# Denominators copied from their bank to SBUF before the reciprocal, and a wait of its own for every tile of values, in an attention kernel

## The diff under test

VectorE copies the summed denominators from bank 7 to SBUF, into `vd[:, 684:912]`, and signals a new semaphore `s_dc`; the reciprocal then reads that copy. The range is overwritten by the product that follows the reciprocal. In step 3 TensorE waits for `s_dc` in place of `s_rc`, the semaphore of the reciprocal. Apart from that, the values of a step no longer wait once, at their first tile, for the last exponential of their step; each tile waits for its own exponential.

```diff
--- before.py
+++ after.py
@@ -182,7 +182,7 @@
         s_xl = [sem("s_xl0"), sem("s_xl1")]
         s_s, s_ex, s_v = sem("s_s"), sem("s_ex"), sem("s_v")
         s_ud, s_ue = sem("s_ud"), sem("s_ue")
-        s_vd, s_dd, s_rc, s_nt, s_o = sem("s_vd"), sem("s_dd"), sem("s_rc"), sem("s_nt"), sem("s_o")
+        s_vd, s_dd, s_dc, s_rc, s_nt, s_o = sem("s_vd"), sem("s_dd"), sem("s_dc"), sem("s_rc"), sem("s_nt"), sem("s_o")
 
         s_tx = [sem("s_tx%d" % i) for i in range(3)]
         s_xh, s_bo, s_xb, s_xbh = sem("s_xh"), sem("s_bo"), sem("s_xb"), sem("s_xbh")
@@ -503,7 +503,9 @@
 
             p, c = ci // NCH, ci % NCH
             e.wait_ge(s_dd, ci + 1)
-            e.reciprocal(out=vd[:, 456:684], in_=bank(7)[:, 0:228]).then_inc(s_rc, 1)
+            e.tensor_copy(out=vd[:, 684:912], in_=bank(7)[:, 0:228]).then_inc(s_dc, 1)
+            e.wait_ge(s_dc, ci + 1)
+            e.reciprocal(out=vd[:, 456:684], in_=vd[:, 684:912]).then_inc(s_rc, 1)
             e.wait_ge(s_rc, ci + 1)
             e.tensor_tensor(out=vd[:, 684:912], in0=vd[:, 0:228], in1=vd[:, 456:684], op=AL.mult
                             ).then_inc(s_nt, 1)
@@ -889,8 +891,8 @@
                                      Vp[:, v0 + 32 * q:v0 + 32 * q + 32], Pr[:, a:a + CW],
                                      start=(t == 0 and kb == 0), stop=(t == TPC - 1 and kb == 1),
                                      skip_group_check=True, tile_position=(0, 32 * q))
-                        if t == ts[0] and kb == 0 and q == 0:
-                            m._wait_ge(s_ex, TPP * p + TPC * c + ts[-1] + 1)
+                        if kb == 0 and q == 0:
+                            m._wait_ge(s_ex, i + 1)
                 for q in range(4):
                     a = 912 * (i % 6) + 456 * (q // 2) + CW * (q % 2)
                     kb = 2 * t + q % 2
@@ -945,7 +947,7 @@
                     tensor_values(e, n)
                 if k == 3 and n > BPC:
 
-                    e.wait_ge(s_rc, n // BPC)
+                    e.wait_ge(s_dc, n // BPC)
                 for (u, c0, c1) in STEPS[n]:
                     tensor_unit(e, u, c0, c1)
                 if k == 2 and n > BPC:
```

## The computation

```python
def _L0_attn_ref(x, w_v, b_v, w_wqk, b_wqk, w_qk, b_qk, w_out, b_out, w_pos_embedding, pos_embedding):
    # b = 2, L = 8192, DIM = 1024, h = 16 heads of 64, windows of ws = 64
    v = x @ w_v + b_v
    ...                                       # windowed attention: wout
    qk = x @ w_qk + b_qk
    q, k = jnp.split(qk, 2, axis=-1)
    q = _split_heads(q, h)
    k = _split_heads(k, h)
    vg = _split_heads(v, h)
    dots = jnp.einsum('bhid,bhjd->bhij', q, k)
    g_bias = pos_embedding[L - 1 - jnp.arange(L)]
    dots = dots + g_bias                      # depends on the key alone
    attn = jax.nn.softmax(dots, axis=-1)
    out = jnp.einsum('bhij,bhjd->bhid', attn, vg)
    out = out.transpose(0, 2, 1, 3).reshape(b, L, h * HEAD_DIM)
    return (wout + out) @ w_out + b_out

x = x + _L0_attn_ref(_layernorm(x), ...)
x = x + _L0_ffn_ref(_layernorm(x), ...)       # r * (relu(xk @ W_k)**2 @ W_v), r = sigmoid(xr @ W_r)
```

## Baseline

| | us |
|---|---|
| median of 3 runs (lowest, highest) | 2755.75 (2752.7, 2804.9) |
| the profiled execution | 2753.91 |
| its span on the slowest core (all cores: 2733.2 to 2752.3) | 2752.3 |
| ScalarE busy (share of the span) | 2244.6 (82%) |
| TensorE matmuls busy | 2436.6 (89%) |
| VectorE busy | 798.7 (29%) |
| chain that ended last, by engine | PE 45%, ACT 44%, DVE 4% |

### Its profile

One profiled execution on the slowest core, in us unless ns is written; L12 is line 12 of the kernel. 1 busy time (PEld: TensorE's weight loads), 2 busy tenths in 40 slices (PEclk: granted clock), 3 DMA queues, 4 the chain that ended last, 5 costly groups with the idle time before them and its releaser, 6 DMA issues.

```text
span 2752.3 us, 104469 instructions; the slowest of 8 cores (2733.2 to 2752.3 us)
## 1 busy us (share of the span) xinstructions
PE 2436.6 (89%) x48023; PEld 1427.6 (52%) x48107; DVE 798.7 (29%) x1257; ACT 2244.6 (82%) x2698; POOL 105.6 (4%) x112
## 2 busy tenths in 40 slices
PE   4899788999899989999999989889898988877898
PEld 2455444556555656555555555555555554443443
DVE  4566663121121212212121111111111110116665
ACT  3333566999899989999999999999999999984553
POOL 1000001000000000000000000000000020002100
PEclk9999999999999999999999999999999999998999
DMA  9420786231231232132034122312311262010101
GB/s 219 105 63 17 210 268 211 84 120 49 80 109 57 79 88 78 49 120 69 26 125 148 49 79 94 87 49 94 117 49 69 95 126 49 3 59 5 62 39 54
DMA packets 69625, 244.38 MB, mean 89 GB/s; under 512 B 21828, under 2 KB 28100, under 8 KB 52808
## 3 DMA queue, kind: packets, MB, share of 16 engines
q1 hardware_dynamic: 31496, 185.10, 19.6%
q0 software_dynamic: 36256, 52.43, 8.6%
q10 hardware_dynamic: 1440, 0.16, 0.1%
HBM read 214.61 MB, written 41.94 MB: 93 GB/s over the span
## 4 chain that ended last, share of the span: by engine, by line
PE 45%; ACT 44%; DVE 4%; issue 3%; DMA 3%; another core or an unknown queue 0%; POOL 0%; ACTq 0%; DVEq 0%; POOLq 0%
ACT Pr L1147 43%; PE PS L888 8%; PE PS L867 8%; PE PS L923 7%; PE PS L703 4%; PE PS L897 3%; PE PS L687 3%; PE PS L996 2%; PE PS L1005 2%; PE PS L986 2%; PE PS L961 1%; DMA wkq<-w_qk 1%; DVE bst L330 1%; DMA v_d<-vst 1%; PE PS L671 1%
## 5 line engine op out<-in xcount | busy, mean ns | idle before, releaser
L1147 ACT ACTIVATE Pr<-PS 128x912 bf16<-128x912 f32 x2304 | 1922.0, 971 | 91.5 <-PE PS L867 91.1
L867 PE MATMUL PS<-qT,kT 64*128 64x228 bf16 x9216 | 714.2, 262 | 135.0 <-ACT Pr L1147 127.0
L888 PE MATMUL PS<-Pr,Vp 128*32 128x228 bf16 x18432 | 753.9, 264 | 20.9 <-ACT Pr L1147 11.9
L867 PEld LDWEIGHTS PS<-qT,kT 64*128 64x128 bf16 x9216 | 322.0, 94 | 590.3 <-ACT Pr L1147 505.5
L897 PE MATMUL PS<-Pr,f 128*32 128x228 bf16 x9216 | 623.1, 259 | 5.3 <-issue 5.3
L888 PEld LDWEIGHTS PS<-Pr,Vp 128*32 128x32 bf16 x18432 | 403.4, 95 | 178.3 <-issue 147.2
L923 PE MATMUL PS<-xTg,wkq 128*32 128x512 bf16 (+1 forms) x4704 | 311.0, 371 | 22.2 <-DMA wkq<-w_qk 16.3
L486 DVE TENSOR_SCALAR kT<-PS,bqk_s 128x512 bf16<-128x512 f32 x112 | 84.1, 751 | 696.5 <-PE PS L923 696.5
L897 PEld LDWEIGHTS PS<-Pr,f 128*32 128x32 bf16 x9216 | 252.5, 98 | 8.4 <-issue 8.1
L506 DVE RECIPROCAL vd<-PS 128x228 f32<-128x228 f32 x72 | 114.0, 1583 | 198.3 <-PE PS L932 198.3
L923 PEld LDWEIGHTS PS<-xTg,wkq 128*32 128x32 bf16 x4704 | 120.9, 96 | 76.0 <-issue 31.8
(11 more groups left out here) (146 smaller groups left out, 1600.0 us busy)
## 6 DMA issues: line engine op xcount, KB each, us to landing
xTg<-xT_d SPq DMA_DIRECT2D x112, 1024.0 KB, 4.9
Vp<-x_k SPq DMA_DIRECT2D x12, 2048.0 KB, 14.7
xT_d<-xTg SPq DMA_DIRECT2D x16, 1024.0 KB, 8.5
v_d<-vst POOLq DMA_DIRECT2D x32, 512.0 KB, 6.1
Vp<-v_d POOLq DMA_DIRECT2D x32, 512.0 KB, 9.1
kT<-x_k SPq DMA_DIRECT2D x4, 2048.0 KB, 15.8
E<-x_k SPq DMA_DIRECT2D x3, 2048.0 KB, 12.9
y<-Vp SPq DMA_DIRECT2D x12, 512.0 KB, 2.6
```

The source lines that it names most:

```text
L867: m = e.matmul(PS[:, o:o + CW], kT[64 * h:64 * h + 64, k0:k0 + 128], qT[64 * h:64 * h + 64, qs:qs + CW], start=True, stop=True, tile_posit ...
L888: m = e.matmul(PS[32 * q:32 * q + 32, 3072:3072 + CW], Vp[:, v0 + 32 * q:v0 + 32 * q + 32], Pr[:, a:a + CW], start=(t == 0 and kb == 0), s ...
L1147: a = e.activation(out=Pr[:, 912 * (i % 6):912 * (i % 6) + 912].rearrange("p (h m) -> p h m", h=2), in_=bank(2 * (i % 3), 2).rearrange("p ...
```

## Measured

Run time went down by 0.74%.

| | before | after |
|---|---|---|
| median, us (4 runs each) | 2755.8 | 2737.62 |
| lowest, highest, us | 2752.7, 2804.9 | 2733.61, 2789.4 |
| the profiled execution, us | 2753.91 | 2738.82 |
| its span on the slowest core, us | 2752.3 | 2737.0 |

The ratio after to before is 0.9926, 95% interval 0.9899 to 0.9952: 20 us faster (13 to 28), clear of the noise and under 2%. The medians, 18.2 us apart, also count one slower execution of each kernel (2804.9 and 2789.4), which the ratio leaves out. The mean granted clock is the same within 0.003 on every core (0.980 to 0.984 after).

The account below looks back on a forecast made before the run. ScalarE's exponentials were taken to set the pace, with at most 91.5 us idle to win. The copy's 36 x 0.38 + 27 x 0.25, about 20 us, off 2755.75 gave 2735 us, range 2718 to 2758.

Parts of the forecast that it names:

- ScalarE sets the pace, and only its idle time can be won.: Attention stage: ScalarE's exponentials are busy 1922.0 us; a change on TensorE can give back at most their 91.5 us idle.
- The stall of TensorE in step 3 goes, 0.3 to 0.45 us a chunk, 36 times 0.38.: First four pairs, 36 chunks: the copy frees bank 7 far ahead of TensorE's projections, saving 0.3 to 0.45 us per chunk.
- 27 chunks of the later pairs at a quarter of a microsecond.: Chunks after the first four pairs, where TensorE has slack: the copy gains part, counted as 27 x 0.25 us.
- The total of 20 us.: Whole kernel: 36 x 0.38 + 27 x 0.25, about 20 us, all from the copy; the last pair gains nothing.
- A met wait is free; the values' own waits give 1 to 3 us.: Value matmuls: new waits are met on arrival; gain only where a chunk ends with two tiles, 1 to 3 us in all.
- The last chunk pays 0.5 us.: End of the last chunk: the added copy lies on the path only there, costing about 0.5 us.
- The strongest way to the other side: Value matmuls: 1512 more met waits, some 0.1 us each, add about 60 us net, 2815 us; slower by over 2%: 0.06.

## Looking back

### Why the prediction was right, and where its sizes were off

**The main cause.** The kernel became about 20 us faster (ratio 0.9926; the medians went from 2755.8 to 2737.62 us) mainly because PSUM bank 7 is now free when TensorE wants it. The bank holds the summed denominators of the chunk before; TensorE's projections of step 3 overwrite it and had to wait for its reader. That reader was a 1.58 us reciprocal and is now a 0.40 us copy. Three positions of the same release, each in a kernel whose tiles of values wait for their own exponentials, show the dependence (a chunk is 32 exponentials on ScalarE, in 11 steps of TensorE): with the bank released by the copy, the exponential behind step 3 comes 0.16 us late and a steady chunk takes 27.32 us; by the reciprocal alone 0.43 and 27.60; by copy and then reciprocal 0.92 and 28.09. Step 3 is the place: in the last pair of heads that has projections the chunks without one in step 3 take 26.80 to 26.84 us in all three, and steady chunks of the pair behind it, which has no projections, 26.35. With the copy put in and the values' waits left as they were, the whole became 11 us faster (5.5 to 16.5); with the waits alone it was 2 us faster, not clear of nothing.

**"ScalarE sets the pace, and only its idle time can be won."** Right. The exponentials' busy time stayed at 1922 to 1925 us, and the idle time ahead of them fell by 15.6 us in the median of the 8 cores (80.1 to 91.5 before, 62.7 to 74.8 after). A TensorE that is busy for 89% of the span shows nothing of the kind by itself; what decided was whom the exponentials waited for, and in which step.

**"The stall of TensorE in step 3 goes, 0.3 to 0.45 us a chunk, 36 times 0.38."** The mechanism was right and the size too high. TensorE's 0.32 us of idle weight loading went wholly, but the exponential's pause fell only from 0.43 to 0.16 us. With the copy alone the steady chunk went from 27.67 to 27.40, so the term is 0.27 us a chunk, not 0.38, and it counts in 35 chunks, as the first has no sums before it to wait for; their lengths add up to 8.2 us less, against 13.7. Together with the waits it is 0.35 us a chunk and 11.7 us in all. Two rows of step 3 before the change, the third score tile and the first projection matmul, show where the difference lies:
```profile
1018.14 0.11 PEld L867 LDWEIGHTS PS<-qT,kT 64*128 64x128 bf16 x4 [0.46 <-ACT Pr L1147]
...
1019.60 1.05 PE L923 MATMUL PS<-xTg,wkq 128*32 128x512 bf16 x16
```
The projection matmul came 1.46 us behind the score tile; after the change it is 1.20 (1037.61 to 1038.81). That is 0.26 us; the rest of the 0.32 us in which no weights were loaded was probably covered by matmuls still running. The 0.16 us that stay are not of the bank: this third score tile has itself waited for an exponential, its load comes some 0.1 us behind that exponential, and from the load to the exponential behind step 3 it is still 2.57 us (2.85 before), while the three exponentials between take 2.52 (an estimate, half of the 5.04 us of six).

**"27 chunks of the later pairs at a quarter of a microsecond."** The sum was close, 6.2 us with both parts and 5.4 with the copy alone against 6.75, and its make-up was not: it is not every chunk a little. The chunks with a projection in step 3 (5 of 9 in each pair) gained about 0.5 us each (27.54 to 27.02; 0.45 with the copy alone), as the pause behind step 3 was 0.61 us there and fell to 0.15 (core 4, third chunk of the last pair with projections, before and after):
```profile
2046.55 16.70 ACT L1147 ACTIVATE Pr<-PS 128x912 bf16<-128x912 f32 x20 [0.61 <-PE PS L867]
```
```profile
2025.09 16.70 ACT L1149 ACTIVATE Pr<-PS 128x912 bf16<-128x912 f32 x20 [0.15 <-PE PS L869]
```
The others gained nothing (26.84 both times) or 0.07 to 0.08 from the waits; a pair's first chunk is irregular and blurs the sum. The loop that spreads the projections over the steps could have told this beforehand.

**The total of 20 us.** It is what the whole measured, but not for the reasons given. All 20 us were put on the copy, which put in alone gained 11 (5.5 to 16.5); the 1 to 3 us for the waits and the 0.5 us for the last chunk were left out of the sum. The chunk lengths give 17.9 us for both parts. That the forecast was met so closely is partly luck.

**"A met wait is free; the values' own waits give 1 to 3 us."** Right by the steady chunk, unclear by the whole. The waits alone moved the pause behind the chunk's last step from 0.25 to 0.17 us and the chunk by 0.07 us, 2.5 us over 36 chunks; but all chunks of the first seven pairs together came out only 0.4 us shorter, and the whole 2 us, with an interval that includes zero. The added waits inside the values cost nothing visible: after the change, as before it, the weight loads of the three tiles of values follow one another without a gap. The usual 0.19 us ahead of the first one is not a wait for an exponential, and it stayed too. It stands where TensorE goes from 64x128 score tiles to 128x32 value tiles. The Trainium skill, page "TensorEngine Tiling (Array Packing)", section Key Properties, says that a change of tiling mode drains the engine; the place of the 0.19 us agrees with that, though no run here took the change of mode away.

**"The last chunk pays 0.5 us."** The direction was right, the size too small: 0.85 us. The chain that ended last, core 4, at the last denominators, after the change:
```profile
2449.24 0.41 DVE vd L506
...
2449.69 0.40 issue
2450.09 1.59 DVE vd L508
...
2451.77 0.41 DVE vd L510
```
There is no later chunk to hide the copy. Its start and the reciprocal's are 0.85 us apart here, on all 8 cores, against 0.50 in the chunks before it (1037.02 to 1037.52): besides the copy's 0.40 us, some 0.35 more passed in which VectorE waited for nothing that the profile shows. Why, no run shows. In the same chunk the finer waits give some back: it is 25.75 us long in the kernels that have them and 26.04 in the kernel before.

**The strongest way to the other side** was that a met wait in mid-stream costs TensorE some 0.1 us, for 2815 us in all. The kernel with only the waits changed measured a ratio of 0.9994 (0.9981 to 1.0007), so no such cost shows. Nor does the 2815 follow from its terms: two thirds of 1512 waits at 0.1 us are 101 us, less the 20 gained 81, for 2836 or so.

**What stays open.** The chunks of the first seven pairs sum to 13.6 us less with the copy alone and 0.4 us less with the waits alone, but 17.9 with both. In steady chunks the two parts add up within 0.01 us (0.27 and 0.07 against 0.35); the rest lies in irregular chunks, most of them the first of a pair and those shortly before the fifth pair. There a core can lose up to 4.6 us; in those looked at the weight loads' rows name no engine, and at the start of a pair the matmuls' rows name a transfer of weights. The slowest core before the change took 1972.1 us from its first copy to its last, 5.1 more than the median of the cores, and the slowest core sets the measured time. Whether that rest is of the change or of the single execution was not settled.

### What to carry to other kernels

When an engine waits for a PSUM bank, count from the end of the last read to the moment at which the writer wants it. A short copy in front of a long operation delayed that operation by 0.50 us here, which cost nothing where VectorE had time, and freed the bank 1.2 us sooner; at the end of the stage, where nothing hides it, it cost 0.85. Such a change is worth only what the pacing engine's own pauses show behind that step, so count the chunks in which the step is full and has something to wait for (50 of 72 here: 35 and 15) and take the pause's fall, not the stall of the engine that waited. Waiting tile by tile instead of for the last of three cost nothing that shows, but gave something only where the last tile was really late.

### What the runs showed of the hardware

The reciprocal held TensorE up although it had ended before TensorE was ready. Before the change it ended at 1019.13 us, the last value weights were loaded at 1019.25, and yet the next load came only at 1019.57, 0.44 us behind the reciprocal's end; in the kernel in which TensorE waited for copy and reciprocal together the distance is 0.43 us (1031.28 to 1031.71). So, as an estimate from these two, this wait has to be met some 0.4 us ahead to leave TensorE's weight loads without a gap; after the change it was met 1.29 us ahead (1037.42 to 1038.71) and there was none. It is not the same for every wait: the third score tile of step 3 was loaded some 0.1 us behind the end of the exponential that it waited for (1037.61 against 1037.50, an estimate from 1034.98 and half of 5.04). In the kernel that wait is attached to a matmul, while the one for bank 7 stands as an instruction of its own ahead of the projections; no run here shows whether that is the reason. A 228-column fp32 reciprocal cost the same from PSUM as from SBUF (1583 and 1578 ns), four times a copy of the same columns (396 ns). The Trainium skill, page "PSUM — Partial Sum Buffer", section "PSUM bank collisions raise a hardware error", asks for a semaphore by bank and quadrant and not by address, also between a read and a write; every kernel here keeps to that, as in step 3 TensorE waits for the last read of bank 7 or, with copy and reciprocal awaited together, for the operation behind it, and no run here shows what happens without.
